# A row of maxima issued by ScalarE in three slots, and a piece of context loaded one slot later

## The edit

In slots 1, 2 and 14 (`rows_by_act`) the first of the two rows of maxima of the second half (`m_in..1`) is issued by ScalarE, right behind its own copy of these maxima to `nmT`; SyncE issues the second row alone, in its old place. The load of the last quarter of the context (`load_c(4)`) moves from the end of slot 1 to slot 2, behind the first half's rows of maxima and ahead of the second group of pieces. `max_rows` itself is now shared and takes the queue and the rows as arguments.

```diff
+        def max_rows(queue, dst, b, src, name, chosen=(0, 1)):
+            for r in chosen:
+                queue.dma_start(dst[KROWS + r:128:HALF, :, 0, b * T:(b + 1) * T],
+                                src[r * H:(r + 1) * H, b]).then_inc(sems[name], 16)
+
+        def rows_by_act(s, h):
+            return h.first(3) and not h.first() or s.left() == 0
...
                 if h and not h.first(2):
                     w(sp, "nmT_set", 2 * h.n + 1)
-                    max_rows(qk_st[h.par], 0, nmT, f"m_in{h.par}0")
+                    max_rows(sp, qk_st[h.par], 0, nmT, f"m_in{h.par}0")
+                if h and h.first(3) and not h.first(2):
+                    load_c(4)
                 if a:
...
                     stack(sp, qk_st[a.par], qkp, f"qk_in{a.par}", SELF_ORDER[1])
...
                 if h:
                     w(sp, "nmT_set", 2 * h.n + 2)
-                    max_rows(qk_st[h.par], 1, nmT, f"m_in{h.par}1")
+                    max_rows(sp, qk_st[h.par], 1, nmT, f"m_in{h.par}1", (1,) if rows_by_act(s, h) else (0, 1))
                 if a:
                     if not a.first(2):
                         w(sp, "qk2_set", a.n + 1)
                         stack(sp, qk_st[a.par], qkp, f"qk_in{a.par}", SELF_ORDER[2])
-                if h and h.second():
-                    load_c(4)
...
                     if t == 5 and h:
                         empty_max(h, 1, "max_s1", "mts_ps", nmT, "nmT_set", "m_in")
+                        if rows_by_act(s, h):
+                            w(act, "nmT_set", 2 * h.n + 2)
+                            max_rows(act, qk_st[h.par], 1, nmT, f"m_in{h.par}1", (0,))
```

More of the change, by code:

```diff
@@ L432, in _ @@
             load_x(2)
[L434 to L437, removed]
             def slot(s):
@@ L451, in slot @@
                     w(sp, "nmcT_set", 2 * e.n + 2)
-                    max_rows(qkc_st[e.par], 1, nmcT, f"mc_in{e.par}1")
+                    max_rows(sp, qkc_st[e.par], 1, nmcT, f"mc_in{e.par}1")
                 if f:
@@ L500, in slot @@
                     w(sp, "nmcT_set", 2 * f.n + 1)
-                    max_rows(qkc_st[f.par], 0, nmcT, f"mc_in{f.par}0")
+                    max_rows(sp, qkc_st[f.par], 0, nmcT, f"mc_in{f.par}0")
             def between(s):
@@ L520, in _ @@
             w(sp, "nmcT_set", 2 * p13.n + 2)
-            max_rows(qkc_st[p13.par], 1, nmcT, f"mc_in{p13.par}1")
+            max_rows(sp, qkc_st[p13.par], 1, nmcT, f"mc_in{p13.par}1")
             w(sp, "qc1_set", p14.n + 1)
@@ L550, in _ @@
                     w(sp, "nmcT_set", 2 * p.n + b + 1)
-                    max_rows(qkc_st[p.par], b, nmcT, f"mc_in{p.par}{b}")
+                    max_rows(sp, qkc_st[p.par], b, nmcT, f"mc_in{p.par}{b}")
             def store(g, par):
```

## The computation

```python
x_norm = modulate(_ln(x), shift_a, scale_a)
q, k, v = heads(x_norm @ W_qkv + b_qkv)
attn_out = softmax(q @ k.T * scale) @ v
x = x + gate_a[:, None] * (attn_out @ W_proj + b_proj)
q_c = heads(_ln(x) @ W_qc + b_qc)
k_c, v_c = heads(_ln(context) @ W_kvc + b_kvc)
x = x + (softmax(q_c @ k_c.T * scale) @ v_c) @ W_cproj + b_cproj
x_norm2 = modulate(_ln(x), shift_m, scale_m)
x = x + gate_m[:, None] * (gelu(x_norm2 @ W_mlp1 + b_mlp1) @ W_mlp2 + b_mlp2)
```

## Where the time went without the edit

| what | before |
|---|---|
| median of 3 runs (lowest, highest) | 377.65 us (375.75, 378.58) |
| the profiled execution: time, span | 376.56 us, 374.5 us |
| busy: TensorE, VectorE, ScalarE, GpSimd | 91%, 70%, 72%, 56% |
| `qk_st<-qkp` on SyncE's queue | x94, 128 KB each, 2.5 us to landing |
| `xs<-x` on SyncE's queue | x3, 512 KB each, 5.1 us to landing |
| `ctx_sb<-ctx` on SyncE's queue | x3, 308 KB each |
| one issue by ScalarE at 6.30 us | 0.69 us |
| TensorE's waits for `qk_st<-qkp`, from 40 to 110 us | 3.3 us in 3 |
| ScalarE idle before the exponentials at 44.95 and 62.50 us | 1.47 us, 1.03 us |
| end of ScalarE's copy to nmT, start of its next exponential, in slot 14 | 256.21 us, 256.41 us |

### One profiled run, no edit

One profiled execution on the slowest core, in us unless ns is written; L12 is line 12 of the kernel. 1 busy time (PEld: TensorE's weight loads), 2 busy tenths in 40 slices (PEclk: granted clock), 3 DMA queues, 4 the chain that ended last, 5 costly groups with the idle time before them and its releaser, 6 DMA issues. The chain is left out here.

```text
span 374.5 us, 16029 instructions
## 1 busy us (share of the span) xinstructions
PE 339.9 (91%) x5888; PEld 231.6 (62%) x5888; DVE 263.8 (70%) x671; ACT 269.8 (72%) x526; POOL 210.0 (56%) x479
## 2 busy tenths in 40 slices
PE   4677877899899999999999999999798999999996
PEld 3455545577676767777677777767665445554444
DVE  6956658698878889887888979888766754443401
ACT  2336465878888887888879888888776756776673
POOL 6862666777767787777877777777455220112100
PEclk9998889999999999999999999999999999999999
DMA  5744552444344444434344344444324200102001
GB/s 131 155 104 129 140 148 59 95 112 104 86 103 106 100 103 97 101 86 111 93 111 112 74 100 114 100 110 96 89 72 98 68 4 3 30 28 56 28 28 56
DMA packets 65788, 33.13 MB, mean 88 GB/s; under 512 B 8471, under 2 KB 65495, under 8 KB 65751
## 3 DMA queue, kind: packets, MB, share of 16 engines
q1 hardware_dynamic: 63847, 32.36, 35.6%
q10 hardware_dynamic: 1904, 0.27, 0.6%
HBM read 4.83 MB, written 2.10 MB: 18 GB/s over the span
## 5 line engine op out<-in xcount | busy, mean ns | idle before, releaser
L862 DVE TENSOR_REDUCE mx<-wide 128x8 f32<-128x1024 f32 x64 | 78.2, 1221 | 26.4 <-PE wide L1347 26.1
L1080 ACT ACTIVATE p_c<-wide 128x1024 f32<-128x1024 f32 x64 | 65.5, 1023 | 21.5 <-PE wide L1358 20.5
L1080 ACT ACTIVATE p_s<-wide 128x1024 f32<-128x1024 f32 x64 | 65.7, 1026 | 12.5 <-PE wide L1358 12.2
L862 DVE TENSOR_REDUCE mxc<-wide 128x8 f32<-128x616 f32 x64 | 50.7, 792 | 4.4 <-PE wide L1347 4.0
L1369 PE MATMUL ps_o<-p_s,v_m 128*32 128x128 f32 x1024 | 42.4, 284 | 0.2
L1369 PE MATMUL ps_o<-p_c,vc_m 128*32 128x128 f32 x1024 | 41.3, 279 | 0.3 <-ACT p_c L1080 0.3
L1347 PE MATMUL wide<-qk_st 62*128 62x128 bf16 x512 | 26.6, 226 | 11.7 <-DMA qk_st<-qkp 6.6
L1347 PEld LDWEIGHTS wide<-qk_st 62*128 62x128 bf16 x512 | 15.2, 97 | 27.9 <-DVE mx L862 13.0
L1410 PE MATMUL wide<-m_nT,w_sb 128*128 128x512 f32 x64 | 30.1, 600 | 0.2 <-DVE mxc L862 0.2
L1369 PEld LDWEIGHTS ps_o<-p_s,v_m 128*32 128x32 f32 x1024 | 25.0, 111 | 7.5 <-issue 1.9
L1369 PEld LDWEIGHTS ps_o<-p_c,vc_m 128*32 128x32 f32 x1024 | 24.1, 109 | 7.0 <-issue 0.5
(11 more groups left out here) (182 smaller groups left out, 822.9 us busy)
## 6 DMA issues: line engine op xcount, KB each, us to landing
qk_st<-qkp SPq DMA_DIRECT2D x94, 128.0 KB, 2.5
qkc_st<-qkcp SPq DMA_DIRECT2D x90, 128.0 KB, 2.5
out<-m_out SPq DMA_DIRECT2D x7, 256.0 KB, 2.3
xs<-x SPq DMA_DIRECT2D x3, 512.0 KB, 5.1
qk_st<-nmT SPq DMA_DIRECT2D x64, 4.0 KB
qkc_st<-nmcT SPq DMA_DIRECT2D x64, 4.0 KB
ctx_sb<-ctx SPq DMA_DIRECT2D x3, 308.0 KB
w_sb<-L_xcond_W_mlp SPq DMA_DIRECT2D x2, 256.0 KB, 3.0
```

Source lines behind the costliest of these rows:

```text
L862: nc.vector.reduce_max(mxt[:, b].rearrange("q (x r) -> q r x", r=2)[:, r], src, AX.X, negate=True).then_inc(sems[done], 1)
L1080: nc.scalar.activation(dst[u % 2][:].rearrange("k x q -> k (x q)"), ps_st[:].rearrange("k s x -> k (s x)"), ACT.Exp, scale=SCALE).then_inc ...
```

## Measured

About level: a run takes 0.48% less time than it did.

| what | before | after |
|---|---|---|
| median of 22 runs each (lowest, highest) | 376.88 us (372.61, 379.17) | 374.53 us (371.77, 378.40) |
| ratio to before, 95% interval | 1 | 0.9952 [0.9929, 0.9975] |
| the profiled execution: time, span | 376.56 us, 374.5 us | 373.07 us, 371.1 us |

The kernel became faster by 0.48%, about 1.8 us (0.0048 x 376.88), with 0.9 to 2.7 us inside the interval. The profiled execution gained 3.5 us, more than the median. The ratio leaves out runs more than 1.5% above the fastest of their kernel, so it is not the ratio of the two medians.

What follows compares the result with a forecast made beforehand. A transfer was taken to bound the start of a slot where the change acts. 0.58 + 0.57 - 0.2 gave about 1.0 us off, so 376.7 us, range 374.6 to 378.7, with 92% for within 1%.

Steps and rivals of the forecast that it cites:

- The first scores of a slot wait for the last pieces, which stand behind the rows in SyncE's order: Start of a slot: TensorE waits for the last of six stacked pieces, issued behind the rows; 1.64 us at slot 2.
- That takes 0.58 us off the wait of 1.64 us ahead of slot 2: Start of slot 2: one row fewer, half of 1.16 us, brings the last two pieces forward by about 0.58 us.
- No other loss hung on this wait: Ahead of slot 2: no further loss was named; the sum holds only 0.58, 0.57 and minus 0.2 us.
- In slot 2 nothing comes off, since the pieces had waited for their data: Slot 2: rows end at 65.11, pieces start at 65.56, read as a wait for data; no gain.
- 0.57 us off the wait of 1.02 us ahead of slot 15: Slot 14 into 15: pieces right behind rows of 1.15 us; one row fewer takes 0.57 us off.
- The issue on ScalarE costs 0.2 us: Added ScalarE issues, about 0.7 us each: idle time covers slots 1 and 2; slot 14 loses up to 0.3, summed as 0.2.
- The moved load of context counts zero: Load leaves the queue behind slot 1's last pieces and comes ahead of slot 2's; counted as zero.
- The strongest way to the other side, that the load in slot 2 holds back the pieces for slot 3 by 3.1 us: Slot 2: 308 KB of context delay slot 3's pieces about 3.1 us, ending at 379.8 us; no separate chance given.

## Review

### Why the prediction was right in direction and too small

**Main cause.** About 1.0 us was forecast and about 1.8 us measured (0.9952 [0.9929, 0.9975] of before). In the profiles the kernel became faster because the last pieces of a pair's queries and keys are issued 0.6 to 0.7 us earlier once SyncE has one row of maxima fewer to issue, and so got through before a load of TensorE's instructions took one of the DMA engines for about 1 us. (A slot is one round of the pipeline; slot 2 starts at 51.32 us in the kernel before.) With only the rows split, the two profiles showed no wait ahead of slot 2 (1.64 and 2.13 us in two profiles before), TensorE at 2.4 GHz throughout slot 2 (1.2 GHz for 3.4 us before), and 30.2 to 30.4 us from slot 1 to slot 3 where it had been 34.0 to 35.0; the timings of that kernel were 0.9953 [0.9909, 0.9998] and 0.9912 [0.9880, 0.9944] of before. The loads are TensorE's: with 64 tiny matmuls added at its start and every transfer as before, they moved with its code, from 49.10 to 45.76 us, and the wait ahead of slot 2 was 0.51 us, while the pieces and rows one beat earlier came late instead (a wait of 1.71 us) and the kernel was no faster (0.9988 [0.9955, 1.0021]). So the split alone is shown to be enough for the gain. It is not shown to be the only way to it: the moved load of context alone was timed as fast, by a way that stays open (below).

Point by point:

- *The first scores of a slot wait for the last pieces, which stand behind the rows in SyncE's order*: right. One row fewer had the pieces of slot 1 issued by 47.13 us instead of 47.83.
- *That takes 0.58 us off the wait of 1.64 us ahead of slot 2*: mis-sized, and the step that failed most. All 1.64 us went. A wait was priced as if it shrank by what its last transfer is brought forward. By the packet records, in the kernel before 125 of the last 128 packets of the pieces had started by 49.24 us, before TensorE was ready for them (51.32 less 1.64, or 49.68 us). The last three started from 50.14 to 50.38 us, at the end of a 16 KB packet of instructions (49.10 to 50.16 us). After, all 128 had started by 48.51 us, and the packet of instructions came at 48.70. So the wait was nearly all due to that packet, and the 0.70 us of earlier issue counted by getting the pieces in ahead of it: with only the load of context moved, one profile had pieces issued as late as before and none of them held up, and the wait was 0.28 us. In two further profiles of the whole change the packet came only at 50.70 and 50.72 us, 1.6 us behind the last piece (49.14 us), more than the 0.6 us of one row; whether such a late load is luck or goes with the change is not shown.
- *No other loss hung on this wait*: not priced at all. In slot 2 before, TensorE ran at 1.2 GHz from 53.3 to 56.7 us, after it had stood still until 51.32. Of ten profiles (two of the kernel before, three of the whole change, three with only the load moved, two with only the rows split), all four with a wait of 1.6 us or more ahead of slot 2 had 1.2 GHz in slot 2, and none of the six others. When SyncE issued the next pair's first piece, in the middle of slot 2, the kernel after had gained another 0.9 us: that issue came at 55.45 instead of 58.22 us, 2.77 earlier, less the 1.84 of the first scores.
- *In slot 2 nothing comes off, since the pieces had waited for their data*: wrong, and GpSimd's row in the timeline of the kernel before says so; it writes the part that these pieces carry:

```profile
61.44 1.16 POOL L608 TENSOR_TENSOR qkp<-qkr,qkp 128x512 bf16<-128x512 f32 x1
```

  In the kernel before it was done at 62.60 us, ahead even of the rows (63.97), so the gap of 0.45 us between rows and pieces was not a wait for data; what it was stays open. The wait ahead of slot 3 fell from 0.92 to 0.34 us, and it did so every time: 0.92 to 0.97 us in the five profiles with both rows on SyncE, 0.21 to 0.35 us in the five with the rows split. No piece was held up there in any of them, so here the earlier issue alone did it. In three of the five with both rows on SyncE, those with two waits of 0.85 us or more around the start of slot 3, TensorE ran at 1.2 GHz there too, for about 3.3 us; in none of the five with the rows split.
- *0.57 us off the wait of 1.02 us ahead of slot 15*: not a fixed amount. Of five profiles with the split, three had no wait there and two still 1.13 and 1.17 us. In these two a load of TensorE's instructions started with the pieces (257.02 and 257.04 us) and their last packets came when it was over, from 258.2 us on; in the three the load started less than 0.2 us before the last packet and held up none. In the three, the cross scores later in that slot waited 0.6 to 0.8 us for their own pieces, so little of it lasts.
- *The issue on ScalarE costs 0.2 us*: nothing. It took 0.54 to 0.60 us, and the next exponential still waited 0.67 to 1.42 us for TensorE.
- *The moved load of context counts zero*: not borne out by the timings. The load moved alone, with both rows on SyncE, took 0.9943 [0.9911, 0.9976] and 0.9944 [0.9912, 0.9975]. Its three profiles do not say how: two had the full wait ahead of slot 2 (1.90 and 2.21 us), and in the third the instructions came late and it was 0.28 us; all three executions, 377.3 to 379.0 us, were as long as those before (376.6 and 378.6 us). How the load's place saves time in the executions that were timed without a profile stays open. Clearing the way for the pieces ahead of slot 2 does not explain it: the wait there stayed in two of the three, and with the rows split and the load right behind the pieces there was none.
- *The strongest way to the other side, that the load in slot 2 holds back the pieces for slot 3 by 3.1 us*: did not happen; that wait was 0.34 us.

Why 1.8 us and not the 4 us by which the stretch from slot 1 to slot 3 shrank? Some of it was given back: with the rows split alone, and with the whole change, one profile each had a new wait of 1.80 and 1.46 us for cross-attention's pieces near 74 to 75 us. And the executions of the kernel after that were profiled (373.1 to 373.6 us) lay below its median of 374.53. That executions timed without a profile lose or keep the wait from one to the next, as the profiles do, is argued from the traces, not shown.

Two pages of the Trainium skill bear on the main cause. "DMA: Bandwidth & Descriptors", section "Queues, rings and completion order", says that each DMA engine takes turns between the queues that have work for it, a packet at a time. The trace of the kernel before fits this: the last three of 128 packets came at the end of one 16 KB packet of another queue. "Runtime: NRT & Kernel Launch", section "Instruction fetch mechanics", says that an engine's instructions are refilled in blocks of 16 KiB through a DMA queue of its own, at a cost that is mostly hidden. The size agrees (24 packets, 0.39 MB in the profile after). The cost showed here in the data that shared the DMA engine: 1.6 to 2.2 us of waiting ahead of slot 2.

### What to carry to other kernels

A wait for a transfer does not shrink one for one with the time by which the transfer is issued earlier: ask what else uses the DMA engines at that moment, and whether standing still costs the clock afterwards. In written-out stretches of a program, the loads of instructions belong to the traffic; a transfer that the next stage waits for should be through before one, and a few tenths of a microsecond can decide (the last piece at 48.51 and the load at 48.70 us was in time). But look at more than one profile: the same load can come 2 us later in the next execution. Before a gap between two issues is called a wait for data, look up when the data was written.

### What the runs showed of the hardware

In this kernel, loads of TensorE's instructions appear only where the program is new to it. In the kernel before, from 36 to 117 us (slots 1 to 3 written out and the start of the loop) the DMA table has twelve of them:

```profile
q1 hardware_dynamic: 16829, 8.58, 44.1%
q8 instruction: 12, 0.20, 1.1%
q14 instruction: 7, 0.06, 0.2%
```

and from 117 to 248 us, where the loop repeats, none:

```profile
q1 hardware_dynamic: 25306, 12.89, 41.5%
```

The next one comes at 249.06 us, in slot 14, which is written out. The twelve cost 1.1% of the DMA engines' time in their stretch; the one near slot 2 went with 1.6 to 2.2 us of waiting by TensorE where it met the pieces. Their moment was not fixed: with the same program and the same work ahead of it, the load near slot 2 started at 48.70, 50.70 and 50.72 us in three profiles of the kernel after.
